# 64-token attention: first feed-forward products of two lanes placed elsewhere, token shift made lane by lane

**Profiler page.** One profiled execution on the slowest core, in us unless ns is written; L12 is line 12 of the kernel. 1 busy time (PEld: TensorE's weight loads), 2 busy tenths in 40 slices (PEclk: granted clock), 3 DMA queues, 4 the chain that ended last, 5 costly groups with the idle time before them and its releaser, 6 DMA issues.

```text
span 2763.1 us, 61433 instructions
## 1 busy us (share of the span) xinstructions
PE 2596.0 (94%) x23844; PEld 1789.5 (65%) x23844; DVE 1642.4 (59%) x4295; ACT 1839.9 (67%) x4424; POOL 1025.6 (37%) x876
## 2 busy tenths in 40 slices
PE   7999999899999998999999997998998998988998
PEld 4655656449899884788888883554555663553554
DVE  6564747475545548556666666774774236755774
ACT  6676767427676661778787875875785417776775
POOL 2332323213323310545454533552553014542551
PEclk9999999999999998999999999999999999999999
DMA  1010000000000002000000003111210002201210
GB/s 59 1 44 1 13 10 1 4 9 2 2 2 2 2 2 61 21 2 2 2 2 2 2 2 127 47 35 28 54 47 5 25 20 60 49 20 35 50 39 16
DMA packets 35411, 63.13 MB, mean 23 GB/s; under 512 B 11542, under 2 KB 15670, under 8 KB 34102
## 3 DMA queue, kind: packets, MB, share of 16 engines
q1 hardware_dynamic: 35126, 59.21, 7.8%
HBM read 23.62 MB, written 1.15 MB: 9 GB/s over the span
## 4 chain that ended last, share of the span: by engine, by line
PE 76%; DVE 8%; ACT 7%; issue 3%; SPq 3%; POOL 1%; DMA 1%; DVEq 0%; POOLq 0%; ACTq 0%
PE bank L807 65%; PE bank L1036 6%; PE bank L1173 3%; SPq L772 3%; ACT work L1430 1%; ACT work L1323 1%; PE bank L883 1%; DVE work L1619 1%; ACT bank L1299 1%; ACT squared L1301 1%; DMA work<-work 1%; ACT squared L1295 1%; ACT work L1291 1%; POOL work L1993 1%; DVE centered L1550 1%
## 5 line engine op out<-in xcount | busy, mean ns | idle before, releaser
L1749 DVE TENSOR_REDUCE low<-bank 128x1 f32<-128x512 f32 (+22 forms) x512 | 292.9, 573 | 290.6 <-PE bank L807 288.8
L1291 ACT ACTIVATE low<-bank 128x512 f32<-128x512 f32 (+3 forms) x544 | 434.4, 919 | 0.0
L807 PE MATMUL bank<-table_keys,halves 128*128 128x512 f32 (+3 forms) x1536 | 414.9, 378 | 2.6 <-ACT low L1384 2.4
L807 PE MATMUL bank<-work 128*64 128x128 f32 (+6 forms) x4192 | 343.2, 294 | 40.8 <-DVE work L1841 20.4
L807 PEld LDWEIGHTS bank<-work 128*64 128x64 f32 (+4 forms) x4192 | 248.6, 144 | 204.7 <-issue 149.8
L1384 ACT ACTIVATE low<-bank,low 128x512 f32<-128x512 f32 (+23 forms) x384 | 224.9, 586 | 228.4 <-DVE low L1749 223.2
L1944 POOL TENSOR_TENSOR halves<-squared,const 128x512 fp32r<-128x512 f32 x128 | 135.6, 1060 | 502.1 <-PE bank L807 502.1
L1291 ACT ACTIVATE work<-bank 128x512 f32<-128x512 f32 (+4 forms) x389 | 199.8, 539 | 132.9 <-PE bank L807 67.9
L807 PEld LDWEIGHTS bank<-table_keys,halves 128*128 128x128 f32 x1536 | 241.9, 189 | 42.2 <-issue 11.9
L1430 ACT ACTIVATE work<-work 128x192 f32<-128x192 f32 (+1 forms) x512 | 218.7, 431 | 38.5 <-DVE work L1834 38.5
L1993 POOL TENSOR_TENSOR work<-work 128x768 f32<-128x768 f32 x128 | 187.7, 1467 | 136.0 <-DVE work L1845 136.0
(11 more groups left out here) (203 smaller groups left out, 5373.2 us busy)
## 6 DMA issues: line engine op xcount, KB each, us to landing
work<-work SPq DMA_DIRECT2D x512, 64.0 KB, 2.0
slot<-in_wW SPq DMA_DIRECT2D x4, 1605.5 KB, 6.6
slot<-in_wA SPq DMA_DIRECT2D x4, 837.0 KB, 6.1
table_low<-embv_padded SPq DMA_DIRECT2D x2, 1536.0 KB, 6.4
table<-in_dft SPq DMA_DIRECT2D x1, 3072.0 KB, 11.7
slot<-in_wE SPq DMA_DIRECT2D x2, 584.0 KB, 3.8
squared<-in_x SPq DMA_DIRECT2D x4, 256.0 KB, 6.4
shifted<-embv_padded SPq DMA_DIRECT2D x2, 512.0 KB, 8.2
```

What stands on the lines that cost most here:

```text
L807: return pe.matmul(o, l, r, start=start, stop=stop)
L1291: return act.activation(dst, src, ACT.Identity)
L1749: dve.tensor_reduce(out=NBR[:, t.G % 4:t.G % 4 + 1], in_=bank[t.G % 2][:, 0:score_columns(t)], axis=AX.X, op=ALU.max, negate=True).then_in ...
```

**Timings so far.**

- median of three runs: 2771.79 us (2771.15 to 2778.8)
- the profiled execution: 2765.04 us, span 2763.1 us
- mean granted TensorE clock: 0.983
- TensorE matmul busy: 2596.0 us, 94% of the span
- ScalarE busy: 1839.9 us, 67%
- VectorE busy: 1642.4 us, 59%
- GpSimd busy: 1025.6 us, 37%
- chain that ended last: PE 76%, DVE 8%, ACT 7%, issue 3%, SPq 3%

**Task.**

```python
def shift_token(t):
    t1, t2 = jnp.split(t, 2, axis=-1)
    t2 = jnp.pad(t2, ((0, 0), (1, 0), (0, 0)))[:, :-1]
    return jnp.concatenate([t1, t2], axis=-1)

def _layer(x, wqkv, qs, ksc, wo, lg, lb, w1, b1, w2, b2):
    h = shift_token(x)
    q, k, v = jnp.split(h @ wqkv, 3, axis=-1)      # then 8 heads of 64
    q = l2norm(q) * qs
    k = l2norm(k) * ksc
    q, k = rotary_xpos(q, k)
    o = local_attention(q, k, v)                   # windows of 64, the window before and its own
    x = x + o.transpose(0, 2, 1, 3).reshape(b, n, INNER) @ wo
    h = shift_token(x)
    h = (h - h.mean(-1)) / jnp.sqrt(h.var(-1) + 1e-05) * lg + lb
    a, g = jnp.split(h @ w1 + b1, 2, axis=-1)      # 341 columns each
    x = x + (a * jax.nn.gelu(g, approximate=False)) @ w2 + b2
    return x
```

**Patch.**

- Lane 0's six first feed-forward products become steps of their own (`w_up`): one at pair step 28, one at 30, two at 32 behind the scores' place and ahead of the values, one at 33, one at 34 ahead of lane 3's output product. Their banks are taken out of the pool until the feed-forward.
- Lane 1's six stand right behind lane 3's output product, ahead of lane 0's products with `w2`. `w_mlp` of lanes 0 and 1 then does only what is left; lanes 2 and 3 are as before.
- The first token shift no longer waits for all lanes: each lane is copied when it is normed, and the pad columns are cleared behind lane 3's copy. VectorE waits for that ahead of each layer's first scores.

```diff
--- before.py
+++ after.py
@@ -143,6 +143,7 @@
     "w_turn": (("w_turned_act", 1, 1), ("w_turned_dve", 1, 1)),
     "w_values": (("w_heads_copied", 1, 1),),
     "w_out": STREAM,
+    "w_up": (("w_gelu", HT_W, 1),),
     "w_mlp": tuple((x, HT_W, j + 1) for j in range(HT_W) for x in ("w_gelu", "w_gated")) + STREAM,
     "h_kernels": (("h_taps", 1, 1),) + each("h_spectra", 4),
     "h_project": each("h_projected", 3),
@@ -180,13 +181,18 @@
             seen["affine"] = seen.get("affine", 0) + 1
         if kind == "core":
             step.tile = tuple(newest)
-        for name, a, b in LAST_READ.get(kind, ()):
+        reads = LAST_READ.get(kind, ())
+        if kind == "w_mlp" and more.get("tile"):
+            reads = STREAM
+        if kind == "w_up":
+            reads = (("w_gated" if more["i"] % 2 else "w_gelu", 0, HT_W * more["u"] + more["i"] // 2 + 1),)
+        for name, a, b in reads:
             b_ = min(HELD if kind in ("a_values", "w_values") else state["pool"], key=lambda one: (newest[one], one))
             banks.append(b_)
             before.append(newest[b_])
             newest[b_] = len(released)
             released.append((name, state["stream"] + 1 if name == "stream_done" else a * n + b))
-        state["tile"] += len(LAST_READ.get(kind, ()))
+        state["tile"] += len(reads)
         if kind in ("enter", "a_out", "a_mlp_down", "expert_out", "r_out", "w_out", "w_mlp", "h_out", "fold"):
             state["stream"] += 1
             lane_stream[lane] = state["stream"]
@@ -365,6 +371,14 @@
                         add("w_value", c=0, i=a)
             pairs = [(c, i, hp) for c in range(C) for hp in range(PAIRS) for i in range(0, NT, 2)]
             first, held = seen.get("w_scores", 0), None
+            ups = [[], []]
+
+            def up(lane, apart=None):
+                had = state["pool"]
+                state["pool"] = had if apart is None else apart
+                ups[lane].append(add("w_up", c=lane, i=len(ups[lane]), u=seen.get("w_mlp", 0) + lane))
+                state["pool"] = tuple(b for b in had if b != banks[-1])
+
             for j in range(len(pairs) + 3):
                 c, at = divmod(j, lane_pairs)
                 r = lane_items + j
@@ -377,6 +391,12 @@
                     rotate(r)
                 if j < len(pairs):
                     add("w_exps", c=lane, i=i, hp=hp)
+                if j in (len(pairs) - 4, len(pairs) - 2, len(pairs)):
+                    up(0)
+                if j == len(pairs):
+                    up(0)
+                if j == len(pairs) + 1:
+                    up(0, HELD)
                 if 2 <= j <= len(pairs) + 1:
                     lane, i, hp = pairs[j - 2]
                     if i == 0:
@@ -396,6 +416,8 @@
                 if 1 <= j <= len(pairs):
                     lane, i, hp = pairs[j - 1]
                     add("w_turn", c=lane, i=i, hp=hp)
+                if c == C and at == 2:
+                    up(0)
                 if c and at == 2:
                     add("w_out", c=c - 1)
                 if 0 < c < C and at == 2:
@@ -406,9 +428,12 @@
                     add("norm_scale", c=c - 1, **of_shifted)
             state["pool"] = range(BANKS)
             add("shift", c=3, via="stream")
-            add("w_mlp", c=0)
+            for one in range(2 * HT_W):
+                up(1)
+                state["pool"] = range(BANKS)
+            add("w_mlp", c=0, tile=ups[0])
             add("norm_mean", c=3, **of_shifted)
-            add("w_mlp", c=1)
+            add("w_mlp", c=1, tile=ups[1])
             add("norm_scale", c=3, **of_shifted)
             if layer < DEPTH_W - 1:
                 weights()
@@ -635,6 +660,9 @@
             a, w = table_[name]
             s = slots[step.load % 2]
             return s[:, a + lo:a + lo + (w if width is None else width)]
+
+        def mlp_tiles(s):
+            return [one.k for one in s.tile] + [s.k] if s.tile else [s.k + j for j in range(2 * HT_W + 1)]
 
         def bc(ap, shape):
             return ap.broadcast_to(shape)
@@ -1202,12 +1230,17 @@
                     last = mm(o[:, :], wt(s, WW, "o", pt * P, P), AW[:, pt, :], start=(pt == 0), stop=(pt == PAIRS - 1))
                 last.then_inc(tile_full, 1)
 
+            def w_up(s):
+                pe.wait_ge(sem("norm_done"), C * s.norm + s.c + 1)
+                mm(take(s.k)[:, :], wt(s, WW, ("w1g", "w1a")[s.i % 2], s.i // 2 * P, P), normed[:, s.c, :]).then_inc(tile_full, 1)
+
             def w_mlp(s):
-                pe.wait_ge(sem("norm_done"), C * s.norm + s.c + 1)
-                for j in range(HT_W):
-                    mm(take(s.k + 2 * j)[:, :], wt(s, WW, "w1g", j * P, P), normed[:, s.c, :]).then_inc(tile_full, 1)
-                    mm(take(s.k + 2 * j + 1)[:, :], wt(s, WW, "w1a", j * P, P), normed[:, s.c, :]).then_inc(tile_full, 1)
-                o = take(s.k + 2 * HT_W)
+                if not s.tile:
+                    pe.wait_ge(sem("norm_done"), C * s.norm + s.c + 1)
+                    for j in range(HT_W):
+                        mm(take(s.k + 2 * j)[:, :], wt(s, WW, "w1g", j * P, P), normed[:, s.c, :]).then_inc(tile_full, 1)
+                        mm(take(s.k + 2 * j + 1)[:, :], wt(s, WW, "w1a", j * P, P), normed[:, s.c, :]).then_inc(tile_full, 1)
+                o = take(mlp_tiles(s)[-1])
                 for j in range(HT_W):
                     pe.wait_ge(sem("w_gated"), HT_W * s.n + j + 1)
                     last = mm(o[:, :], wt(s, WW, "w2", j * P, P), HW[:, s.n % 2, j, :], start=(j == 0), stop=(j == HT_W - 1))
@@ -1273,7 +1306,7 @@
                          a_scores=a_scores, a_turn=a_turn, a_values=a_values, a_values_on=a_values_on, a_out=a_out, a_mlp=a_mlp, a_mlp_down=a_mlp_down, gate=gate, gate_turn=gate_turn,
                          expert=expert, expert_out=expert_out, r_project=r_project, core=core, r_out=r_out,
                          w_rotate=w_rotate, w_length=w_length, w_value=w_value, w_scores=w_scores, w_turn=w_turn,
-                         w_values=w_values, w_values_on=w_values_on, w_out=w_out, w_mlp=w_mlp, h_kernels=h_kernels,
+                         w_values=w_values, w_values_on=w_values_on, w_out=w_out, w_up=w_up, w_mlp=w_mlp, h_kernels=h_kernels,
                          h_project=h_project, h_turn=h_turn, h_forward=h_forward, h_inverse=h_inverse, h_out=h_out)
             pe.wait_ge(sem("const_loaded"), 16)
             for s in plan:
@@ -1443,7 +1476,7 @@
 
             def w_mlp(s):
                 for j in range(HT_W):
-                    act.activation(GW[:, s.n % 2, j, :], full(s.k + 2 * j)[:, :], ACT.Gelu, bias=wt(s, WW, "b1g", j, 1))\
+                    act.activation(GW[:, s.n % 2, j, :], full(mlp_tiles(s)[2 * j])[:, :], ACT.Gelu, bias=wt(s, WW, "b1g", j, 1))\
                         .then_inc(sem("w_gelu"), 1)
                 act.preload_act_table_set("natural_log_exp_and_others")
 
@@ -1826,6 +1859,8 @@
 
             def w_scores(s):
                 small = small_w[:, s.n % 4]
+                if s.c == 0 and s.hp == 0 and s.i == 0:
+                    dve.wait_ge(sem("pad_cleared"), s.n // (DEPTH_W * C * PAIRS * NT // 2) + 1)
                 banks = [full(s.k + a) for a in range(2)]
                 for u in range(2):
                     lo = 64 if s.i + u else P
@@ -1849,11 +1884,11 @@
 
             def w_mlp(s):
                 for j in range(HT_W):
-                    o = full(s.k + 2 * j + 1)[:, :]
+                    o = full(mlp_tiles(s)[2 * j + 1])[:, :]
                     dve.wait_ge(sem("w_gelu"), HT_W * s.n + j + 1)
                     dve.scalar_tensor_tensor(out=HW[:, s.n % 2, j, :], in0=o, scalar=wt(s, WW, "b1a", j, 1),
                                              in1=GW[:, s.n % 2, j, :], op0=ALU.add, op1=ALU.mult).then_inc(sem("w_gated"), 1)
-                add_residual(s, s.k + 2 * HT_W, inner, wt(s, WW, "b2"))
+                add_residual(s, mlp_tiles(s)[-1], inner, wt(s, WW, "b2"))
 
 
             def h_forward(s):
@@ -1909,16 +1944,14 @@
                 if s.n == 0:
                     pool.memset(shifted[half:P, :, 0:1], 0.0).then_inc(sem("first_cleared"), 1)
                     pool.wait_ge(sem("first_cleared"), 1)
-                if s.c == 0 and s.via == "norm":
-                    for lane in range(C):
-                        source_ready(pool, s, lane)
-                    stage = s.n // (2 * DEPTH_W * C)
-
-                    pool.memset(PW.rearrange("p a b t -> p (a b) t")[:, :, 0:P], 0.0).then_inc(sem("pad_cleared"), 1)
-                    pool.wait_ge(sem("pad_cleared"), stage + 1)
                 pool.tensor_copy(shifted[0:half, s.c, :], inner[0:half, s.c, :])
                 pool.tensor_copy(shifted[half:P, s.c, 1:T], inner[half:P, s.c, 0:T - 1]).then_inc(sem("shift_done"), 1)
                 pool.wait_ge(sem("shift_done"), s.n + 1)
+                if s.c == C - 1 and s.via == "norm":
+                    stage = s.n // (2 * DEPTH_W * C)
+
```

(12 more changed lines are left out.)

**Outcome.** The edit hardly moved the run time (-0.34%).

The kernel after takes 2763.16 us, the median of seven runs (2760.69 to 2768.6), against 2772.02 us for the kernel before in the same comparison (seven runs, 2771.15 to 2778.8). The ratio is 0.9966 with a 95% interval of 0.9955 to 0.9977, so it is faster by 0.34%, or about 9 us. The profiled execution took 2762.86 us, its span is 2760.9 us and its mean granted TensorE clock 0.982.

What follows compares the result with a forecast made beforehand. It took TensorE to wait at two stage starts and among the last pairs, then to be full through the feed-forward. Minus 10, minus 4, plus 2, plus 4 gave minus 8 from 2771.8: 2764 us, range 2756 to 2772.

Steps and rivals of the forecast that it cites:

- The starts of the stage: At the stage's two starts, ScalarE begins 5 us earlier, right behind the last lane's norm: minus 10 us.
- Lane 0's products among the pairs: Last pairs: products fit TensorE's waits, output product some 0.3 us later; two layers keep the clock, minus 4 us.
- Lane 1's products ahead of lane 3's mean: Feed-forward: TensorE newly waits about 4.4 us, plus 1 us for a bank, so lane 0's 5.2 us shortens nothing.
- The half clock behind the new wait: Feed-forward: the new wait may bring half clock into full work; plus 4 us allowed over the four layers.
- The sum: Whole kernel: minus 10, minus 4, plus 2, plus 4, so minus 8 us from 2771.8.

**Why the prediction was right, and which of its terms missed.**

**What decided it.** The kernel is 9 us faster because the stage's first token shift no longer waits for all four lanes and for the clearing of the pads: with the lane-by-lane shift alone, on top of the kernel before, the kernel took 0.996 of the time before (0.9945 to 0.9976), and with the moved products alone 1.0009 (0.9997 to 1.002). The moved feed-forward products cancel themselves: they free about 8 us among the last pairs and cost 11.7 us in the feed-forwards. The forecast was 2764 us, within 2756 to 2772; 2763.16 us were measured.

**The starts of the stage: right.** The forecast was 5 us at each of two starts, because ScalarE could begin right behind the last lane's norm. Measured from the last norm to GpSimd's first addition: 12.04 us before and 7.01 after at the first start, 12.22 and 7.19 at the second, 5.03 us each time.

**Lane 0's products among the pairs: right in kind, the half clock too small.** The forecast was that they fit into TensorE's waits, that the output product comes 0.3 us later in each layer, and that two layers regain about 4 us in all of half clock (TensorE's 1.2 GHz level), 2.8 us net. The waits of 2.54 and 0.69 us are indeed filled. From GpSimd's row for the 28th of a layer's 32 pairs to lane 3's residual behind the output product, the kernel before took 25.36, 28.09, 28.30 and 24.19 us, and the kernel after 24.45 us in each layer. The fourth layer, whose clock had stayed up, became 0.26 us longer there, as forecast. The other three became 8.4 us shorter, so the half clock regained is 9.2 us and not 4, and 8.1 us are left net. The term counted the output product alone, in the two layers where it was slow (5.62 and 6.38 us, 3.60 after). Other rows of the last pairs ran at half clock too (16 passes of the values at 1.97 us and not 1.09), and in a third layer the clock fell and was back before the output product. The products in the waits are what keeps it up: those 25 us showed half clock in six of the eight layers of the two profiled kernels without them, and took 24.44 to 24.46 us in all sixteen layers of the four kernels with them.

**Lane 1's products ahead of lane 3's mean: right.** The step was that lane 0's 5.2 us would not shorten the feed-forward, since lane 1's six products no longer cover the run of centring, square, table load, Gelu and gate, so that TensorE waits 4.4 us there and 1 us for a bank. Measured are waits of 4.46 and 0.68 us. With lane 1's products put back behind the mean and lane 0's left among the pairs, the kernel took 2737.78 us, 0.9888 of the kernel before (0.9868 to 0.9909). Each feed-forward (from lane 3's residual behind the output product to the last lane's residual) then lasts about 29.24 us, against 32.62 before and 34.6 to 36.1 in the kernel after. So moving lane 1's products costs the change about 25 us.

**The half clock behind the new wait: too small.** The forecast allowed 4 us in four layers, as though it came in some of them. It came in all four: the six passes behind the wait took 5.46, 4.34, 5.46 and 5.27 us against 2.74. With four products put into the wait, which nobody reads, they took 2.81 us everywhere and the four feed-forwards lasted 9.8 us less. The Trainium skill, page "TensorE: Matmul & The Clock Gate", Part 1 (The HAM clock gate), has the array's clock throttled by default and released by activity. The trace agrees with it: 0.99 granted up to the end of the wait and 0.54 behind it, and 1.00 in the same place when the wait is filled with useless work.

**The sum.** Forecast: 10 for the starts, 2.8 for the last pairs, and 4.8 lost in the feed-forwards, 8 us in all. By rows of the two profiled executions: 10.1 and 8.1 gained, 11.7 lost in the feed-forwards and 0.9 lost in between, 5.6 us in all. The forecast left out what the 0.9 are for the most part: half clock at a layer's first pairs, about 1.2 us each in the first and third layer of the kernel after, and 1.4 us in the fourth of the kernel before. The gain of the last pairs was taken 5.3 us too small and the loss of the feed-forwards 6.9 us too small; both misses are sizes of half clock for the most part, they have opposite signs, and it is luck that they cancel so nearly. The timed ratio says 6 to 12 us, since single executions scatter by several.

**What to carry to other kernels.**

Before you move work off a full engine's path, look at what it was hiding where it stood: here 5.2 us of lane 1's products covered a chain of 4.2 us over VectorE and ScalarE. Moving both lanes' products forward bought nothing (1.0009 of the time before); with lane 1's left in their place the kernel came 25 us under the one with both moved. Spread such products over the waits, one lane into the early waits and one lane kept between a mean and what hangs on it. And where one step waits for all lanes and a clearing, start with the lane that is ready: that gave the 10 us here.

**What the runs showed of the hardware.**

Half clock came without any long wait. In the kernel before no single wait among the last pairs was over 2.54 us, and yet TensorE fell to 0.52 to 0.57 of its clock in three of the four layers; in two of them it was still down in the output product, at 5.62 and 6.38 us, and among the last pairs of the fourth layer, with the same waits, it stayed at 1.00. Behind a wait of 1.85 us at a layer's first pairs the clock fell in the fourth layer of the kernel before and stayed at 1.00 in the same place of the kernel with lane 1's products put back. One wait of 4.46 us brought half clock in eight of eight layers (the kernel after, with the new and with the old token shift): six passes took 4.34 to 5.46 us and not 2.74. One wait of 1.53 us with full work on both sides brought it in none of four. Four useless products in each wait of 4.46 us kept the clock, and the four feed-forwards lasted 9.8 us less.

GpSimd's copies and VectorE's norms were slower where they ran together. At the first start of the kernel after, three copies of 0.61 us took 0.98, 0.95 and 1.06 us, and two norms of 0.69 us took 0.94 and 0.78. The last norm still started 3.55 us behind the first (3.56 before), so the lane-by-lane shift paid nothing for it.
